# Perceiver layer on one core: the inputs projected in three passes instead of keys and values together

## The edit

- The 34 tiles are multiplied by Wk alone (key pass). The turning of a tile's keys comes after the products of the next tile, with two pairs of PSUM banks in turn, and the store of a key tile follows the load of a later tile's rows.
- Then come the queries, unrolled, with Wq in buffers of its own; its first columns are loaded and split while the last key tiles run, and Wv is loaded and split into the buffers of Wk beside query tiles 2 to 5.
- Then the rows are loaded and split a second time and multiplied by Wv (value pass): the latents first, since they still stand in SBUF, then the 32 context tiles. The first queries, keys and part of the first values are loaded in this pass.
- The 34 slots of row maxima of unit 0 move from the start of `cross_attention` into the value pass, two a tile, from its fourth tile on.
- The high and low parts of a value stand side by side in scratch, stored with one DMA a tile instead of two. `minus_half` gets 128 columns instead of 8, so that the buffers behind it stand on multiples of 512 bytes.

The diff, cut to its core:

```diff
-        self.minus_half = self.sbuf("minus_half", [P, KV_HEADS])
+        self.minus_half = self.sbuf("minus_half", [P, P])[:, 0:KV_HEADS]
...
 # SyncE
-            for n in range(2, PIECES):
-                load_weights(n)
+            for k in range(2, HID_TILES):
+                load_key_weights(k)
...
+            load(1, 0)
+            load(1, 1)
+            store_keys(0, 0)
+            with eng.Fori(1, LAST) as i:
                 load(i + 1, 0)
-                store(i, 0)
+                store_keys(i - 1, 1)
                 load(i + 1, 1)
-                store(i, 1)
...
+            for c in range(4, Q_TILES):
+                store_queries(c - 4)
+                load_query_weights(c)
+                if c < 6:
+                    load_value_weights(2 * c - 4)
+                    load_value_weights(2 * c - 3)
...
+            load_again(0)
+            shared.load_queries(eng, q_scratch, 0)
+            shared.load_keys_hi(eng, k_scratch, 0)
+            load_again(1)
+            store_queries(Q_TILES - 1)
+            for n in range(KEY_TILES):
+                store_values(n)
+                if n + 2 < CTX_TILES:
+                    load_again(n + 2)
...
+                    shared.load_first_values(eng, v_scratch)
 # TensorE
-            def products(i, par, first=False):
+            def keys(i, par, ready=None):
                 t = 2 * i + par
                 wait(eng, s_lo, t + 1)
-                wait(eng, s_krow, t)
-                product(K_BANK, par, wk_piece, 0 if first else None).then_inc(s_k, 1)
-                wait(eng, s_vlo, t)
-                product(V_BANK, par, wv_piece, HID_TILES if first else None).then_inc(s_v, 1)
+                wait(eng, s_krow, t - 1)
+                for k in range(HID_TILES):
+                    mm = product(ROW_BANKS[par], par, k, ready)
+                mm.then_inc(s_k, 1)
...
+            with eng.Fori(1, LAST) as i:
+                keys(i, 0)
+                turn_keys(i - 1, 1)
+                keys(i, 1)
+                turn_keys(i, 0)
...
+            def values(n):
+                if n >= 2:
+                    eng.wait_ge(s_lo, KEY_TILES + n - 1)
+                    eng.wait_ge(s_vlo, n - 1)
+                for k in range(HID_TILES):
+                    if k == HID_TILES // 2:
+                        first_maxima(n, 0)
+                    mm = product(value_bank(n), n % 2, k, s_wvlo if n == 0 else None)
+                mm.then_inc(s_v, 1)
+                first_maxima(n, 1)
+
+            def first_maxima(n, half):
+                k = 2 * (n - FIRST_SLOT_TILE) + half
+                if not 0 <= k < MAX_SLOTS:
+                    return
...
+                wait(eng, shared.s_fmax, k - 1)
+                shared.maxima(eng, 0, k, LATENT_BANK + k % 2).then_inc(shared.s_first, 1)
 # VectorE, value pass
+            for n in range(KEY_TILES):
+                low_values(n)
+                if n < CTX_TILES:
+                    low_tile(n % 2, KEY_TILES + n)
+                first_maxima(n)
 # cross_attention, TensorE
             eng.wait_ge(s_ones, 1)
-            wait_unit(0)
-            for k in range(MAX_SLOTS):
-                wait(eng, s_fmax, k - 4)
-                maxima(0, k, k % 5).then_inc(s_first, 1)
             eng.wait_ge(s_spike, 1)
-            spread_maxima(0, O_BANK, True).then_inc(s_mspread, 1)
+            spread_maxima(0, O_BANK, True).then_inc(shared.s_first, 1)
...
-        v_scratch = scratch("v_scratch", (KV_HEADS, P, 2, KEY_TILES, DIM))
+        v_scratch = scratch("v_scratch", (KV_HEADS, P, KEY_TILES, 2, DIM))
```

More of the change, by code:

```diff
@@ L140, in __init__ @@
         self.s_qst = [core.sem(f"i_q_stored{n}") for n in range(2)]
+        self.s_vst = [core.sem(f"i_v_stored{n}") for n in range(2)]
         self.s_ost = core.sem("x_o_stored")
+        self.s_v = [core.sem(f"x_values_loaded{n}") for n in range(2)]
+        self.s_vfirst = core.sem("x_first_values_loaded")
+        self.s_first = core.sem("x_first_maxima_products")
+        self.s_fmax = core.sem("x_first_maxima")
+        self.s_max = core.sem("x_max")
+        self.s_spike = core.sem("x_minus_max_diagonal")
@@ new lines, in max_columns, with wait_unit, maxima @@
+    def max_columns(self, k):
+        if k < UNIT_TILES * MAX_CHUNKS:
+            return [(k // MAX_CHUNKS, k % MAX_CHUNKS, slice(0, BANK))]
+        k -= UNIT_TILES * MAX_CHUNKS
+        return [(2 * k + n, MAX_CHUNKS, slice(n * ROWS, (n + 1) * ROWS)) for n in range(2)]
+    def wait_unit(self, eng, u):
+        eng.wait_ge(self.s_q[u % 3], 16 * (u // 3 + 1))
+        if u % 2 == 0:
+            eng.wait_ge(self.s_khi[u // 2 % 2], 16 * (u // 4 + 1))
+    def maxima(self, eng, u, k, bank):
+        for c, chunk, at in self.max_columns(k):
+            width = at.stop - at.start
+            mm = eng.matmul(self.ps[:, bank, at], self.queries[:, u % 3, 0, c * P:(c + 1) * P],
+                            self.keysT_hi[u // 2 % 2][:, chunk * BANK:chunk * BANK + width], start=True, stop=True)
+        return mm
@@ L245, in project_inputs @@
     s_rstd = core.sem("i_rstd_ready")
-    s_w = [core.sem(f"i_w_loaded{n}") for n in range(4)]
-    s_whi = core.sem("i_w_hi")
-    s_wlo = core.sem("i_w_lo")
+    s_wk = [core.sem(f"i_wk_loaded{n}") for n in range(4)]
+    s_wq = [core.sem(f"i_wq_loaded{n}") for n in range(4)]
+    s_wv = [core.sem(f"i_wv_loaded{n}") for n in range(2)]
+    s_wkhi = core.sem("i_wk_hi")
+    s_wklo = core.sem("i_wk_lo")
+    s_wqhi = core.sem("i_wq_hi")
+    s_wqlo = core.sem("i_wq_lo")
+    s_wvhi = core.sem("i_wv_hi")
+    s_wvlo = core.sem("i_wv_lo")
     s_rows = [core.sem(f"i_rows_loaded{n}") for n in range(2)]
@@ L270, in project_inputs, with wq_raw, wq_piece, by_tile @@
     s_kst = [core.sem(f"i_k_stored{n}") for n in range(2)]
[L271 to L279, removed]
+    s_vst, s_qst = shared.s_vst, shared.s_qst
+    def wq_raw(h):
+        return (w_raw, v_out)[h // 2][:, h % 2, :]
+    def wq_piece(m, par, h):
+        part = (wq_first, *wq_rest)[2 * m + h // 2]
+        return part[:, 2 * (h % 2):2 * (h % 2) + 2, par * BANK:(par + 1) * BANK]
+    def by_tile(raw):
+        return raw.rearrange("p (k n) -> p k n", n=BANK)
     def kT_out(m, par):
         return q_part[m][:, par, :, :].rearrange("p g r -> p (g r)")
[L285 to L301, removed]
+    def v_rows(par):
+        return (w_raw, v_out)[par][:, :, :].rearrange("p two n -> p (two n)").rearrange("p (h m d) -> p h m d", m=2, d=DIM)
+    def value_bank(n):
+        return ROW_BANKS[n % 2]
     with nc.Block() as block:
@@ L306, in _, with load_tile @@
             wq = a["Wq"].rearrange("(k p) n -> p k n", p=P)
+            def load_tile(t, par):
+                return eng.dma_start(rows[:, par, :], a["ctxT"][bass.ds(t, 1), :, :].rearrange("o p n -> (o p) n")).then_inc(s_rows[par], 16)
             def load(i, par):
                 wait(eng, s_lo, 2 * i + par - 1)
[L310 to L316, removed]
@@ L318, in load_q_weights, with load_again, load_key_weights @@
-            def load_q_weights(i, par):
-                c = 2 * i + par
+                load_tile(2 * i + par, par)
+            def load_again(t):
+                if t < 2:
+                    eng.wait_ge(s_qt, Q_TILES - 1 + t)
+                else:
+                    eng.wait_ge(s_lo, KEY_TILES + t - 1)
+                load_tile(t, t % 2)
+            def load_key_weights(k):
+                wait(eng, s_wklo, k - 3)
+                eng.dma_start(wq_raw(k % 4), a["Wk"][k * P:(k + 1) * P, :]).then_inc(s_wk[k % 4], 16)
@@ L334, in store, with load_value_weights, store_keys @@
+            def load_value_weights(k):
+                if k < 2:
+                    eng.wait_ge(s_kt, KEY_TILES)
+                else:
+                    eng.wait_ge(s_wvlo, k - 1)
+                eng.dma_start(k_out[:, k % 2, :], a["Wv"][k * P:(k + 1) * P, :]).then_inc(s_wv[k % 2], 16)
+            def store_keys(i, par):
                 t = 2 * i + par
[L335 to L338, removed]
@@ L369, in _ @@
[L369 to L372, removed]
+                store_keys(i, 0)
+            load_query_weights(0)
+            store_keys(LAST - 1, 1)
+            store_keys(LAST, 0)
+            load_query_weights(1)
+            store_keys(LAST, 1)
+            store_keys(LAST + 1, 0)
+            load_query_weights(2)
+            store_keys(LAST + 1, 1)
+            load_value_weights(0)
@@ L373, in _ @@
+            load_value_weights(1)
+            load_query_weights(3)
+            load_value_weights(2)
+            load_value_weights(3)
+            for c in range(4, Q_TILES):
[4 more added lines that the diff above has]
+                    load_value_weights(2 * c - 3)
+            for c in range(Q_TILES - 4, Q_TILES - 1):
+                store_queries(c)
             for par in range(2):
@@ L384, in _ @@
[L384 to L391, removed]
+            load_again(1)
[4 more added lines that the diff above has]
```

(233 more changed lines are left out.)

434 lines of the change are left out of this document (176 added, 258 removed).

## The computation

```python
def cross(latents, context, Wq, Wk, Wv, Wo, q_norm_w, k_norm_w):   # HEADS 32, KV_HEADS 8, HEAD_DIM 128
    kv = jnp.concatenate([context, latents], axis=1)               # 4096 context rows + 256 latent rows
    q = (latents @ Wq)                                             # 256 x 4096
    k = (kv @ Wk)                                                  # 4352 x 1024
    v = (kv @ Wv)                                                  # 4352 x 1024
    q, k = rms_norm(q, q_norm_w), rms_norm(k, k_norm_w)            # per head of 128
    scores = jnp.einsum('bhgqd,bhkd->bhgqk', qg, k) * scale
    probs = jax.nn.softmax(scores, axis=-1)
    return jnp.einsum('bhgqk,bhkd->bhgqd', probs, v).reshape(...) @ Wo
x = x + cross(layernorm(x), ctx_4096, ...)
x = x + self_attention(layernorm(x), ...)       # 32 heads of 32
x = x + feed_forward(layernorm(x), ...)         # one product with 16 adapters
```

## Where the time went without the edit

| what | value |
|---|---|
| median of 3 runs | 2224.58 us (2224.45 to 2225.55) |
| the profiled execution's own time | 2229.09 us |
| its span in the profile | 2227.2 us |
| TensorE matmuls busy (PE) | 2123.5 us, 95% |
| VectorE busy (DVE) | 1377.3 us, 62% |
| ScalarE busy (ACT) | 1123.3 us, 50% |
| moved by DMA | 258.02 MB, mean 116 GB/s |

### One profiled run, no edit

One profiled execution on the slowest core, in us unless ns is written; L12 is line 12 of the kernel. 1 busy time (PEld: TensorE's weight loads), 2 busy tenths in 40 slices (PEclk: granted clock), 3 DMA queues, 4 the chain that ended last, 5 costly groups with the idle time before them and its releaser, 6 DMA issues. The chain is left out here.

```text
span 2227.2 us, 25984 instructions
## 1 busy us (share of the span) xinstructions
PE 2123.5 (95%) x9766; PEld 1724.8 (77%) x9766; DVE 1377.3 (62%) x1802; ACT 1123.3 (50%) x1419; POOL 761.7 (34%) x364
## 2 busy tenths in 40 slices
PE   6999999999999989799999999999999997888789
PEld 5888888888888878488888888888888885666567
DVE  5322222222222247699999999999999997544654
ACT  4111111111111135188888888888888884342642
POOL 0100000000000001067677677667776765400000
PEclk9999999999999999799999999999999999999799
DMA  7343343434343378402222131304040221283242
GB/s 246 95 126 110 110 125 102 134 94 141 94 136 90 96 236 312 189 10 95 95 83 116 67 132 33 156 20 180 20 173 27 93 85 48 66 322 132 79 69 95
DMA packets 207609, 258.02 MB, mean 116 GB/s; under 512 B 24576, under 2 KB 166144, under 8 KB 200352
## 3 DMA queue, kind: packets, MB, share of 16 engines
q1 hardware_dynamic: 207520, 256.85, 34.9%
HBM read 167.69 MB, written 89.13 MB: 115 GB/s over the span
## 5 line engine op out<-in xcount | busy, mean ns | idle before, releaser
L1004 POOL TENSOR_TENSOR probs_sums<-probs_sums,probs_copies 128x1024 f32<-128x1024 f32 x256 | 621.5, 2428 | 344.0 <-ACT probs_copies L1148 303.5
L1085 PE MATMUL psum<-probs_part,values 128*128 128x512 f32 x1632 | 437.9, 395 | 0.6 <-DVE probs_part L1211 0.6
L1176 DVE TENSOR_REDUCE chunk_max<-psum 128x1 f32<-128x512 f32 (+1 forms) x544 | 366.1, 686 | 57.4 <-PE psum L1021 56.6
L426 PE MATMUL psum<-wk_part,key_rowsT_part 128*128 128x512 f32 x1632 | 382.9, 394 | 11.3 <-DVE wk_part L622 11.2
L1135 ACT ACTIVATE psum<-psum 128x1024 f32<-128x1024 f32 x326 | 277.8, 867 | 199.8 <-DVE psum L1240 199.7
L426 PEld LDWEIGHTS psum<-wk_part,key_rowsT_part 128*128 128x128 f32 x1632 | 305.9, 189 | 74.7 <-issue 10.7
L1085 PEld LDWEIGHTS psum<-probs_part,values 128*128 128x128 f32 x1632 | 304.4, 188 | 70.2 <-issue 7.2
L1062 PE MATMUL psum<-queries,keysT_hi 128*128 128x512 f32 x1088 | 338.9, 393 | 10.9 <-DVE probs_copies L1225 8.8
L401 POOL TENSOR_TENSOR rms_small<-rms_small,minus_half 128x8 f32<-128x8 f32 x42 | 68.8, 1638 | 819.0 <-DVE rms_small L642 819.0
L1211 DVE TENSOR_TENSOR probs_part<-psum,probs_part 128x1024 fp32r<-128x1024 f32 x326 | 334.1, 1038 | 2.2 <-ACT probs_part L1155 1.4
L1155 ACT ACTIVATE probs_part<-psum 128x1024 fp32r<-128x1024 f32 x326 | 281.5, 884 | 0.4
(11 more groups left out here) (176 smaller groups left out, 2080.6 us busy)
## 6 DMA issues: line engine op xcount, KB each, us to landing
k_scratch<-q_part SPq DMA_DIRECT2D x68, 512.0 KB, 6.1
values<-v_scratch SPq DMA_DIRECT2D x8, 2304.0 KB, 8.6
v_scratch<-w_raw SPq DMA_DIRECT2D x34, 512.0 KB, 4.5
v_scratch<-v_out SPq DMA_DIRECT2D x34, 512.0 KB, 3.4
keysT_hi<-k_scratch SPq DMA_DIRECT2D x8, 2176.0 KB, 11.2
key_rows<-in_ctxT SPq DMA_DIRECT2D x32, 512.0 KB, 6.5
values<-v_scratch SPq DMA_DIRECT2D x8, 2048.0 KB, 9.0
wo_raw<-in_Wo SPq DMA_DIRECT2D x16, 1024.0 KB, 7.2
```

The costliest lines, as they stand in the source:

```text
L426: mm = eng.matmul(ps[:, bank + half, :], rowsT[s][:, par, k, :], piece(m, k)[:, half * BANK:(half + 1) * BANK], start=(k == 0 and n == 0), ...
L1004: eng.tensor_tensor(sums[:, u % 2, :, :], sums[:, u % 2, :, :], copies[:, adds(u, s) % 2, :, :], ALU.add).then_inc(s_add, 1)
L1085: mm = eng.matmul(ps[:, O_BANK, :], values[:, v, 2 * s + t, :], probs[p][:, n % 3, t, :], start=(s == 0 and t == 0 and i == 0), stop=(s == ...
L1176: return eng.tensor_reduce(peaks[:, u % 2, c:c + count, chunk], ps[:, bank, :].rearrange("p (c n) -> p c n", c=count), AX.X, ALU.max)
```

## A guess before measuring

The prediction took TensorE to bound the kernel where the change acts, the gain being time it is short of work: 6 + 5 + 23 = 34 us off, giving 2190 us, with a range of 2180 to 2207.

## Measured

The kernel now needs 1.7% less time.

| what | before | with the change |
|---|---|---|
| median | 2225.07 us (2224.45 to 2227.35, 4 runs) | 2188.11 us (2186.41 to 2190.21, 4 runs) |
| ratio | 1 | 0.9833, 95% interval 0.9815 to 0.985 |
| the profiled execution's own time | 2229.09 us | 2190.21 us |
| its span | 2227.2 us | 2188.4 us |

A forecast was written before the change was run, and what follows sets the result against it.

The forecast's parts named there:

- splitting into passes: Key, query and value products: the same TensorE work is kept, so splitting the passes gains nothing in itself.
- The start: From 0 to 50 us, 23 us lost: fewer weight pieces and key transposes no longer waiting take 6 us off.
- The query stage: From 780 to 820 us, 10 us lost: query weights split early, but Wv loaded beside query tiles; 5 us off.
- The maxima: From 900 to 940 us, 27 us lost at VectorE's pace: moving them into the value pass takes 23 us off.
- The strongest way to be slower: Value pass stalls on store, reload, split and reduction: 1.5 us at each of 34 tiles, 51 us, giving 2241 us.

## Review

### Why the prediction was right in its sum and wrong in two of its terms

The prediction gave 2190 us, in a range of 2180 to 2207; the kernel took 2188.11 us. It held that TensorE bounds the stretch, that the change keeps TensorE's work, and that the gain is the time in which TensorE was short of it.

**The main cause** of the 37 us is that: TensorE's stalls and the slow clock behind them went, in four places. With the first unit's maxima put back alone the kernel took 2201.97 us (13.9 us more), with the first Wq columns loaded late alone 2197.69 us (9.6 us more), with the last query tile turned before the value pass alone 2196.07 us (8.0 us more), and with all three 2218.4 us (30.3 us more of the 37). Each of these differences is good to some 4 us. For the remaining 7 us there is the start, read from the traces alone: the first 104 matmuls end at 37.00 us instead of 44.04. No run undid the start by itself.

**That splitting into passes gains nothing by itself** was right, as far as the runs go: with the three parts undone 7.1 us were left, about what the start gives, and the key and value products behind the start took 750.5 us where they had taken 751.6. With the buffers off their alignment alone the kernel took 2187.34 us, as fast. The layout of the values and their one store a tile were not undone alone. What the prediction did not see is that the passes could have lost time. With the key stores put back a tile earlier in SyncE's queue the kernel took 2212.86 us, 24.8 us more. A key tile takes 11.8 us, about half of the 22.6 us of a key and value tile (104 matmuls of 0.217 us), so a row load that stands in the queue behind a store of fresh keys comes too late. The lag of the stores buys that back.

**The start** was put at 6 us, for eight weight pieces instead of sixteen and for transposes that no longer wait. It is 7.0 us by the two traces.

**The query stage** was put at 5 of the 10 us seen from 780 to 820 us, because Wv is now loaded beside the query tiles. This step failed: the loads of Wv cost TensorE nothing. The query tiles run without a wait at 272 GB/s and a DMA share of 0.79, and with the first Wq columns late again the kernel took 9.6 us more. The reading was off as well: the 7.5 us are waits for the weights of the second and third query tiles, not the first, and the slow matmuls behind them run on past the end of that window.

**The maxima** were put at 23 of the 27 us lost from 900 to 940 us. This step failed as well: it gave a whole window to one cause. The window begins with TensorE's 5.55 us wait for the normalisation of the last query tile, and the transposes behind it run at half speed (1.97 against 1.03 us); that is the query stage's, and with that wait put back alone the kernel took 8.0 us more. The maxima are worth 13.9 us; of the 37 reductions that the prediction counted, 32 are the first unit's (its other two have another shape) and five belong to the next one. One term too large by 9 and one too small by 12 or 13 nearly cancelled, and that the sum came so close to 2188.11 us is luck.

**The strongest way to be slower**, a stall of the value pass at every tile on store, reload, split and reduction, did not come: TensorE has no wait from 37 us to the end of the value pass, and VectorE is busy 32 of 100 us there, ScalarE 18.

**Not foreseen** were some 2 us lost in attention's last unit. In both kernels TensorE waits 2.8 us there once for VectorE's copies; with the change the matmuls behind that wait run at the lower clock for a few microseconds (a score matmul 0.63 us long, not 0.39), before they did not. From the first score to the last value products it is 939.6 us against 937.6. The traces of the six altered kernels all show the slow matmuls too, with 938.0 to 939.8 us; of the kernel before there is one trace. What decides it was not tried.

### What to carry to other kernels

Where one engine is saturated, count the time it is short of work, stall by stall, and ask of each window which waits it holds before giving it to a cause: a window cut in equal slices mixes the end of one stage with the start of the next. Work that goes at another engine's pace, like a maximum that is reduced bank by bank, belongs beside long products that don't need that engine. And when a stage is split, its period gets shorter: look again at what stands ahead of each load in an in-order queue, even if the transfers are idle half of the time.

### What the runs showed of the hardware

Behind a wait of 5.55 us for VectorE, TensorE ran at the lower of its two clocks, 1.2 and not 2.4 GHz (granted clock 0.50): the eight transposes there took 1.97 us instead of 1.03, in the kernel before and in the run that put that wait back. Behind a wait of 2.8 us in attention's last unit it ran at the lower clock in all seven traces that hold the change or part of it, and at the higher one in the trace of the kernel before, at the same place of the same work. While one matmul came to each reduction of 0.68 us, the granted clock was 0.60 on the mean of 26 us.

The Trainium skill ("TensorE: Matmul & The Clock Gate", section What's actually happening) has these two clocks, the lower one for an idle array and the higher one for a busy array. The trace agrees, with the transposes' 1.97 us behind the wait and 1.03 us in a busy stretch.
